# Two transformer layers on one core: the softmax weights of two units are transposed together, and evicted five steps behind their scores

**Trace summary.** One profiled execution on the slowest core, in us unless ns is written; L12 is line 12 of the kernel. 1 busy time (PEld: TensorE's weight loads), 2 busy tenths in 40 slices (PEclk: granted clock), 3 DMA queues, 4 the chain that ended last, 5 costly groups with the idle time before them and its releaser, 6 DMA issues. The chain is left out here.

```text
span 2552.2 us, 43160 instructions
## 1 busy us (share of the span) xinstructions
PE 2378.0 (93%) x13984; PEld 1610.8 (63%) x13984; DVE 1763.5 (69%) x4221; ACT 1216.3 (48%) x3463; POOL 851.0 (33%) x1251
## 2 busy tenths in 40 slices
PE   5889999999999999987999999999999999999996
PEld 3556566666666666654666666666666665788885
DVE  5787878887787778787577877878687877312222
ACT  2354544444444444445366666676656656211111
POOL 2343434444444343332144444444343434000000
PEclk8999999999999999997999999999999998999998
DMA  9233221222232222113232122322212142701101
GB/s 347 92 117 101 100 84 63 88 75 100 84 108 73 78 84 84 63 55 125 92 112 81 59 92 82 114 80 80 89 41 100 57 172 92 276 34 71 37 17 37
DMA packets 101614, 238.34 MB, mean 93 GB/s; under 512 B 19689, under 2 KB 23785, under 8 KB 96785
## 3 DMA queue, kind: packets, MB, share of 16 engines
q1 hardware_dynamic: 101392, 235.60, 26.0%
HBM read 155.28 MB, written 80.30 MB: 92 GB/s over the span
## 5 line engine op out<-in xcount | busy, mean ns | idle before, releaser
L348 POOL TENSOR_SCALAR lay_w<-lay_w,lay_rs 128x128 f32<-128x128 f32 (+3 forms) x1024 | 696.3, 689 | 1254.8 <-DVE lay_rs L301 1254.0
L335 ACT ACTIVATE lay_w<-bank,lay_nmax 128x128 f32<-128x128 f32 (+3 forms) x1024 | 541.2, 529 | 824.4 <-DVE lay_nmax L288 817.0
L288 DVE TENSOR_REDUCE lay_nmax<-bank 128x1 f32<-128x128 f32 (+3 forms) x1024 | 493.1, 483 | 388.7 <-PE bank L238 385.6
L250 PE MATMUL bank<-all_ident,lay_w 128*128 128x128 f32 x2560 | 458.0, 278 | 13.8 <-ACT lay_pt L318 6.0
L649 DVE SCALAR_TENSOR_TENSOR lay_lut_w<-lay_eq,lay_lut,lay_lut_w 128x528 f32<-128x528 bf16 x480 | 419.2, 873 | 1.7
L318 ACT ACTIVATE lay_pt<-bank 128x128 f32<-128x128 f32 (+3 forms) x768 | 318.8, 415 | 76.6 <-PE bank L250 74.9
L250 PEld LDWEIGHTS bank<-all_ident,lay_w 128*128 128x128 f32 x2560 | 305.8, 143 | 56.3 <-issue 14.4
L1657 PE MATMUL bank<-lay_f_h,lay_f_w 128*128 128x512 f32 (+1 forms) x1056 | 255.2, 394 | 0.0
L1657 PE MATMUL bank<-lay_wo,lay_ot 128*128 128x512 f32 x768 | 211.7, 412 | 39.6 <-ACT lay_qt L1225 24.4
L234 PE MATMUL bank<-lay_m_kt,lay_m_qt 32*128 32x256 f32 (+3 forms) x1024 | 237.9, 485 | 6.1 <-ACT lay_w L335 5.6
L234 PE MATMUL bank<-lay_kt,lay_qt 64*128 64x128 f32 (+3 forms) x1024 | 224.2, 491 | 13.3 <-ACT lay_w L335 12.0
(11 more groups left out here) (157 smaller groups left out, 2987.7 us busy)
## 6 DMA issues: line engine op xcount, KB each, us to landing
h_work<-lay_hh SPq DMA_DIRECT2D x60, 512.0 KB, 3.0
lay_h<-h_work SPq DMA_DIRECT2D x15, 2048.0 KB, 8.1
x_work<-lay_x SPq DMA_DIRECT2D x24, 1024.0 KB, 4.7
lay_x<-x_work SPq DMA_DIRECT2D x24, 1024.0 KB, 6.1
w_work<-lay_lut_w SPq DMA_DIRECT2D x32, 528.0 KB, 3.1
lay_f_w<-w_work SPq DMA_DIRECT2D x11, 1536.0 KB, 11.8
lay_m_h<-h_work SPq DMA_DIRECT2D x8, 2048.0 KB, 8.0
lay_lut_w<-in_idx_dram SPq DMA_DIRECT2D x32, 264.0 KB, 2.9
```

The costliest lines, as they stand in the source:

```text
L250: mm = pe.transpose(self.bank[self.TURNED[u % len(self.TURNED)]][:, to * P:(to + 1) * P], self.w[:, u % self.WR, m * P:(m + 1) * P], self. ...
L288: dve.tensor_reduce(self.nmax[:, u % self.SMALL:u % self.SMALL + 1], self.scores(u)[:, 0:n * P], AX, ALU.max, negate=True).then_inc(self.s ...
L335: act.activation(self.w[:, u % self.WR, 0:n * P], self.scores(u)[:, 0:n * P], ACT.Exp, bias=self.nmax[:, k:k + 1], accum_out=self.sums[:, ...
L348: pool.tensor_scalar(w, w, self.rs[:, k:k + 1], 1.0, ALU.mult, ALU.mult).then_inc(self.s_norm, 1)
```

**Timings so far.**

- median of three runs: 2554.51 us
- profiled execution, its span: 2554.26 us, 2552.2 us
- TensorE busy: 2378.0 us (93%)
- VectorE, ScalarE, GpSimd busy: 1763.5, 1216.3, 851.0 us
- transposes of the weights (L250), 2560 of them: 458.0 us busy, 13.8 us idle before them
- a run of one such transpose, of four: 0.28 us, 0.60 us
- TensorE busy from 300 to 600 us (grouped-query): 282.10 of 300 us
- TensorE busy from 1310 to 1600 us (second attention): 286.41 of 290 us
- granted clock in these two stretches: 0.99, 1.00

**Task.**

```python
# x: 4 x 512 x 512.
# layer 0, part 1: grouped-query attention, 32 heads of 64, 8 key heads, RoPE, causal
scores = einsum('bhqd,bhkd->bhqk', q, k) / sqrt(64)
probs  = softmax(where(tril, scores, -max))
o      = einsum('bhqk,bhkd->bhqd', probs, v) @ wo.T
# layer 0, part 2: 16 heads of 32, causal, on sequences of 512
# layer 1, part 1: 16 heads of 32, mask is triu(1): each query sees only later keys
# layer 1, part 2: silu(x @ gate.T) * (x @ up.T) @ down.T with weights looked up in a table of 16
```

**Patch.** The lag of transposes and evictions behind the scores goes from 4 steps to 5, and the even step transposes both the unit five steps back (odd) and the one four steps back (even). The odd step has no transposes. Evictions of every unit come in the fifth step behind its scores. The values stay in their steps (LAG + 1 + m with LAG 5 is LAG + 2 + m with LAG 4).

```diff
@@ class Flow
-                self.values_step[self.step(self.end(g)) + self.LAG + 2 + m] = (g, m)
+                self.values_step[self.step(self.end(g)) + self.LAG + 1 + m] = (g, m)
@@ build_layers
     fl = Flow(c, bank, [(ITS, HC, HD, True, (1, 2, 3), 2), (B, MH, MD, True, (1, 3, 4), 3), (B, MH, MD, False, (1, 3, 4), 3)],
-              GAP, 4, pt, wt, consts)
+              GAP, 5, pt, wt, consts)
@@ TensorE
             def turn(step):
-                u = fl.unit_at(step - fl.LAG)
-                if u is not None:
-                    fl.pe_turn(pe, u)
+                for back in (fl.LAG, fl.LAG - 1):
+                    u = fl.unit_at(step - back)
+                    if u is not None:
+                        fl.pe_turn(pe, u)
@@ TensorE, the walk over the steps
                 if step % 2 == 0:
                     scores(step)
                     turn(step)
                     side(step)
                 else:
                     side(step)
-                    turn(step)
                     values(step)
                     values(step + 1)
```

**Effect.** The kernel now needs 1.6% more time.

The changed kernel takes 2598.57 us (median of four runs, 2597.09 to 2602.13) against 2556.57 us for the kernel before in the same comparison: a ratio of 1.0164, with a 95% interval of 1.0143 to 1.0185. That is 42 us slower, where 2550 us and a range of 2537 to 2566 us had been forecast.

A forecast was written before the change was run, and what follows sets the result against it. TensorE was taken to bound the kernel: at most 5 us less of its own time, 5 us less waiting for projection copies and 5 us more for evictions, about 5 us less in sum, gave 2550 us, range 2537 to 2566 us.

The forecast's parts named there:

- The second unit's transposes now need an eviction one step nearer: TensorE's waits on evictions: the other unit's four transposes (0.45 us) just hide the late copy; 5 us added when they don't.
- The way to the slower side: VectorE later in most grouped-query pairs: 0.36 us stall in 64, 23 us, 2578 us; slower by over 0.3%: chance 0.25.
- TensorE's own time does not change: Odd unit's transposes on TensorE: 0.12 us each at the old place, 0.11 in a row; 512 units save 5 us at most.
- ScalarE's waits for transposes are off the path: ScalarE in odd steps no longer waits for transposes, but this wait was said not to lie on the kernel's path.
- the side work's waits for the copies of q and k (5 us less): Projections' waits for ScalarE's copies: only one case in three gets some 0.4 us earlier, 14 times, 5 us saved.

**Why the prediction was wrong.**

The main cause is shown. The change moved the eviction of the even units from the fourth to the fifth step behind their scores. There it stands in ScalarE's queue behind the exponential of the odd step, which waits for VectorE's maximum, and the transposes of the next even step need the bank that it frees. TensorE waited 82.4 us for these copies, against 6.0 before. With nothing else altered but ScalarE's copy moved ahead of that exponential, this wait went, and the kernel took 2558.66 us against 2598.57 changed and 2556.68 before.

- **"The second unit's transposes now need an eviction one step nearer", counted at 5 us.** This is the step that failed, by its size. The mechanism was named and is the one that acts; it cost 82.4 + 8.1 = 90.5 us of waits of the transposes, 80.6 more than the 6.0 + 3.9 before, and some 40 us of the kernel's time, which is what moving ScalarE's copy alone gave back. The size was taken from one moment in which a VectorE copy ended 0.36 us too late and the other unit's transposes covered it. But 82.4 of the 90.5 us are waits for ScalarE, whose copy stands behind an exponential and this behind a maximum, so that the bank came up to 3.1 us late, and the other unit's transposes, which were to hide this, were only one or two in 76 of the 106 waits (one takes 0.28 us, each further one 0.11).
- **The way to the slower side (a stall of 0.36 us in 64 grouped-query pairs, 23 us, 2578 us).** The direction was this; the engine and the place were not. It was laid on VectorE, but 82.4 us of the waits are for ScalarE's copies and 8.1 for VectorE's. It was laid on the grouped-query part, and the two other attentions lost 36 of the 42 us. The stall was there in both, 37.3 and 45.0 us. In the grouped-query part the side work's waits for the copies of q and k shrank by 36.8 us and made up for it, and all of TensorE's waits grew by 6.1 us only. In the others, where TensorE had been busy 286.41 of 290 us, there was hardly any later wait that could take a new one in, and all waits grew by 37.4 us.
- **TensorE's own time does not change (5 us at most).** It held as far as the profiles can tell. TensorE's busy time went from 2378.0 to 2377.2 us. With both engines' copies put first in odd steps and the transposes still together it was 2373.6 us, at the same granted clock of 0.976 as before, and the kernel took 2555.90 us, a ratio of 0.9995 (0.9985 to 1.0006). With ScalarE's copy alone put first it was 2366.5 us, 11.5 less, in a profile with a granted clock of 0.978. The busy time of the transposes alone fell by 458.0 - 401.5 = 56.5 us, of which TensorE's total shows 0.8. A group's busy time counts the overlapping tail of its last transpose, 0.28 - 0.11 = 0.17 us, and 512 such tails less would be 87 us, an estimate from these two durations; that this is the whole reason is not shown.
- **ScalarE's waits for transposes are off the path.** They fell from 74.9 to 1.5 us, and with ScalarE's copy put first they were 2.0 us while the kernel was as fast as before, so they gave nothing by themselves, as was said. What was said of the side work's waits for the copies of q and k (5 us less) was too little: they fell by 36.8 us, from 39.6 to 2.8. The new stall comes before them and may give ScalarE time, but it can't be the whole of it: without the stall they were 10.4 us with ScalarE's copy first, 22.4 with both copies first, and 33.1 with the transposes together and both units evicted in the even step. What sets them is open.
- **Not foreseen: the values.** They had no wait before, 20.8 us changed (and 3.1 put down to a VectorE copy) and 38.9 us with ScalarE's copy first. The odd unit's transposes and copy come later, the values in the old steps, and nearly all of these waits end right behind such a copy. The prediction left this link out.

With the new waits of transposes and values (80.6 and 20.8 us) and the 36.8 us taken off the side work's, 64.6 us would be lost. Smaller waits shortened too: all of TensorE's waits together grew by 6.1 us in the grouped-query part and by 37.4 behind it, 43.5 us in all, and the two profiled spans differ by 42.9 us.

The Trainium skill says in "PSUM — Partial Sum Buffer", section "Engine vs sequencer instructions", that the queues of ScalarE, VectorE and GpSimd are strictly first in, first out. The trace agrees: ScalarE stood idle for 2.54 us ahead of an exponential, with a copy behind it whose input had been ready for some 4 us. The Trainium skill, in "Perfetto Trace Analysis", section "Optimization Strategy", has one look for the gaps of the engine that matters and ask which semaphore each waits for. The gaps before the change were 13.8 us for the transposes and could not show this; what had to be asked was which of the semaphores would come last after it.

Still open: with the transposes together and both units evicted in the even step, behind its exponential, the kernel took 2568.25 us, 12 more than before. Its two late attentions were as long as with ScalarE's copy first, but why its grouped-query part was 16.5 us longer is not known. How fast the kernel gets with the values moved one step later too was not tried.

**What to carry to other kernels.**

When a lag is changed in a software pipeline, go to the double buffer and write down for each use the instruction that frees it, and then all that stands ahead of this instruction in its engine's queue and what that in turn waits for; a copy of 0.27 us behind an exponential that waits for a maximum comes as late as the whole chain. Work whose input is long there belongs ahead of work that still waits, and one move of this kind was worth 40 us here. One moment of the timeline is no price for a wait that recurs in every pair: look at each kind of step, and above all in the stretch in which the bounding engine has no idle time to give.

**What was not expected of the hardware's behaviour.**

- Halves of a change do not add up. Transposes together with the evictions behind the even step's exponential cost 12 us, late evictions with the transposes apart 120 us, and both halves as made 42 us: the harm of the late evictions was kept down by the transposes' new place, in which the odd unit's stand two steps behind the eviction that frees their bank, and not one. The waits for ScalarE's copies were 106 in place of 206.
- The busy share of TensorE misled about its work: the same 2560 transposes were busy 458.0 us in two runs to a pair and 378.8 us in one (with both engines' copies first), at 278 ns each, and the two kernels took the same time, 2556.68 and 2555.90 us.
